# Self-attention output product of a perceiver layer, as twelve fp32r terms in place of four fp32 products

**Trace summary.** How to read it: one execution, slowest core, us unless ns; L and a number is a source line. 1 busy time by engine, 2 the same in 40 slices (tenths; PEclk the granted TensorE clock), 3 DMA queues, 4 the chain that set the end, 5 groups by cost and what they waited for, 6 DMA issues and landing times. The chain is left out here.

```text
span 1221.1 us, 30841 instructions
## 1 busy us (share of the span) xinstructions
PE 1172.8 (96%) x10336; PEld 975.3 (80%) x10336; DVE 910.4 (75%) x2060; ACT 544.9 (45%) x1721; POOL 607.3 (50%) x756
## 2 busy tenths in 40 slices
PE   6999999999999999999996799999999998999998
PEld 6868888888888787888864678878878787799998
DVE  5477787877878777878765787777777879766764
ACT  3444454444444444444442455454545555522221
POOL 0175665665666566665664544545544444412221
PEclk9999999999999999999998999999999998999999
DMA  9321111112111211121140200000000001000000
GB/s 340 119 68 56 56 62 58 52 52 69 53 52 52 66 56 53 53 69 52 52 156 1 104 1 1 1 2 2 1 2 1 1 1 36 1 1 18 17 17 19
DMA packets 26534, 57.21 MB, mean 47 GB/s; under 512 B 3136, under 2 KB 7616, under 8 KB 24768
## 3 DMA queue, kind: packets, MB, share of 16 engines
q1 hardware_dynamic: 26432, 55.96, 13.8%
HBM read 53.86 MB, written 2.10 MB: 46 GB/s over the span
## 5 line engine op out<-in xcount | busy, mean ns | idle before, releaser
L499 POOL TENSOR_TENSOR words<-words 128x384 f32<-128x384 f32 x128 | 131.2, 1025 | 225.0 <-DVE words L1201 225.0
L777 PE MATMUL ps<-rounded 128*128 128x256 f32 (+1 forms) x736 | 227.5, 309 | 4.0 <-DVE words L1305 1.9
L839 PEld LDWEIGHTS ps<-words 128*128 128x128 f32 x1536 | 183.3, 192 | 42.6 <-issue 32.9
L626 ACT ACTIVATE words<-ps,words 128x257 f32<-128x257 f32 x256 | 119.4, 472 | 211.6 <-DVE words L1184 211.6
L778 PE MATMUL ps<-rounded 128*128 128x256 f32 (+1 forms) x736 | 211.9, 288 | 0.0
L779 PE MATMUL ps<-rounded 128*128 128x256 f32 (+1 forms) x736 | 211.6, 288 | 0.0
L839 PE MATMUL ps<-words 128*128 (+1 forms) x1536 | 209.6, 285 | 0.0
L777 PEld LDWEIGHTS ps<-rounded 128*128 128x128 f32 x736 | 140.4, 191 | 14.9 <-issue 9.1
L778 PEld LDWEIGHTS ps<-rounded 128*128 128x128 f32 x736 | 140.7, 191 | 2.3
L779 PEld LDWEIGHTS ps<-rounded 128*128 128x128 f32 x736 | 140.5, 191 | 1.6
L1027 PE MATMUL ps<-words 128*128 128x256 f32 x512 | 125.8, 389 | 0.0
(11 more groups left out here) (109 smaller groups left out, 2433.7 us busy)
## 6 DMA issues: line engine op xcount, KB each, us to landing
words<-in_kvT SPq DMA_DIRECT2D x64, 257.0 KB, 2.7
words<-in_kvn SPq DMA_DIRECT2D x64, 256.0 KB, 2.8
words<-in_pairs SPq DMA_DIRECT2D x8, 1024.0 KB, 7.8
words<-in_x SPq DMA_DIRECT2D x2, 1024.0 KB, 9.7
words<-in_qS SPq DMA_DIRECT2D x1, 2048.0 KB, 10.0
words<-in_gu SPq DMA_DIRECT2D x2, 1024.0 KB, 11.0
words<-in_oS SPq DMA_DIRECT2D x1, 2048.0 KB, 7.7
out<-words SPq DMA_DIRECT2D x8, 256.0 KB, 2.1
```

The costliest lines, as they stand in the source:

```text
L499: nc.gpsimd.tensor_tensor(m1[:, i], m1[:, i], m2[:, i], ALU.add).then_inc(rope_added, 1)
L626: nc.scalar.activation(at[:, i, e], SC(t, p)[:, e], ACT.Exp, bias=nmax[:, i, e:e + 1], accum_out=rsum[:, i, e:e + 1]).then_inc(exp_done, 1)
L777: nc.tensor.matmul(o, wh, xh, start=first and j == 0, stop=False)
L839: last = nc.tensor.matmul(QB(i)[:, cols], A[:, kc, p, cols], hnT[:, kc, tok], start=kc == 0, stop=kc == KD - 1)
```

**Old kernel.**

| what | before |
|---|---|
| median of 3 runs | 1222.56 us |
| profiled execution, its time | 1222.94 us |
| its span | 1221.1 us |
| busy in the span: TensorE, VectorE, GpSimd, ScalarE | 1172.8, 910.4, 607.3, 544.9 us |
| busy from 875 to 925 us: TensorE, VectorE, ScalarE, GpSimd | 49.07, 38.73, 25.85, 23.94 us |
| granted TensorE clock there | 1.00 |

**Reference program.**

```python
x = x + cross_attention(layernorm(x), ctx_512)          # 16 heads, 257 context rows
x = x + self_attention(layernorm(x))                    # 32 query heads, 8 key heads, 64 wide, 32 tokens
x = x + ffn(layernorm(x))                               # silu(gate) * up, 1024 hidden
# self_attention, its end:
attn = softmax(where(causal, scores, min))
out = einsum('bhqk,bhkd->bhqd', attn, v)                # the contexts
out = out.transpose(0, 2, 1, 3).reshape(b, s, 32 * 64)
return out @ o_w.T                                      # the output product: 2048 -> 256
```

**Patch.** The contexts go from PSUM to SBUF as a rounded high part (ScalarE, one 128x512 copy, now behind the Exp) and a low part (VectorE subtracts the high part from PSUM). The output weights are split in the same way, once, in the first tile: GpSimd rounds, VectorE subtracts. The output product is then three fp32r terms for each of its four slices. The block-diagonal copies of all four batches are on ScalarE, in an order of columns that makes the context copy contiguous. To make room, the feed-forward weights lie elsewhere: the down weights are split in the last tile, the gate and up weights after its last query product, and the first two feed-forward steps come later among the last self-attention steps.

```diff
@@ feed-forward order
-            s_step(NF, 0, False, True, 0)
-            for j in range(2):
-                s_step(NF, j + 1, False, True, 0)
-                step(0, j, True, False, True, False)
-            for r in range(3, LAG):
+            for r in range(LAG - 1):
                 s_step(NF, r, False, True, 0)
+            step(0, 0, True, False, True, False)
+            s_step(NF, LAG - 1, False, True, 0)
+            step(0, 1, True, False, True, False)
@@ GpSimd, s_step
+                if cur and not prev and r >= 4:
+                    if r == 4:
+                        pool.wait_ge(ld_o, 16)
+                    four = slice(4 * r - 16, 4 * r - 12)
+                    nc.gpsimd.tensor_copy(WOH[0][:, four], WOS[:, four]).then_inc(wo_hi, 1)
@@ ScalarE, s_step
-                    for b in range(BD_ACT):
-                        last = nc.scalar.copy(bd[32 * b:32 * b + 32, 1 - g, :, 64 * b:64 * b + 64],
-                                              TRS[32 * b:32 * b + 32].rearrange("p (g c) -> p g c", g=4))
+                    for b in range(BT):
+                        dst = bd[32 * b:32 * b + 32, 1 - g].rearrange("p k (c b s) -> p k c b s", c=2, b=BT)[:, :, :, b]
+                        last = nc.scalar.copy(dst, TRS[32 * b:32 * b + 32].rearrange("p (k c s) -> p k c s", k=4, c=2))
                     last.then_inc(bd_act, 1)
-                if alive(r, 4, cur, prev):
-
-                    act.wait_ge(sav_done, n - 3)
-                    at_least(act, sproj_done, n - 4)
-                    for k in range(2):
-                        src = AVS[:, k * 256:(k + 1) * 256].rearrange("p (b c s) -> p b c s", b=BT, c=2)
-                        dst = ctxS[:, g, 2 * k:2 * k + 2].rearrange("p c (b s) -> p b c s", b=BT)
-                        last = nc.scalar.copy(dst, src)
-                    last.then_inc(sctx_evac, 1)
                 if alive(r, 2, cur, prev):
                     act.wait_ge(sshifted, n - 1)
                     nc.scalar.activation(sm[:, g], sm[:, g], ACT.Exp).then_inc(sexp_done, 1)
+                if alive(r, 4, cur, prev):
+
+                    act.wait_ge(sav_done, n - 3)
+                    at_least(act, sproj_done, n - 4)
+                    nc.scalar.copy(ctxH[:, g].rearrange("p k t -> p (k t)"), AVS).then_inc(sctx_evac, 1)
...
-                if is_tile(u, NF - 1) and r < 4:
+                if is_tile(u, NF - 1) and r in (0, 2):
+
+                    if r == 0:
+                        act.wait_ge(ld_d, 16)
+                    rows = slice(4 * (r // 2), 4 * (r // 2) + 4)
+                    nc.scalar.copy(WD[:, 0, rows], rD[:, rows]).then_inc(wd_hi, 1)
+                if not cur and r < 2:
 
                     if r == 0:
                         act.wait_ge(ld_f, 32)
-                    nc.scalar.copy(WGU[:, 0, r // 2, r % 2], rF[r // 2][:, r % 2]).then_inc(wf_hi, 1)
+                        act.wait_ge(sqk_done, 8 * NF)
+                    for k in range(2):
+                        nc.scalar.copy(WGU[0][:, r, k], rF[r][:, k]).then_inc(wf_hi, 1)
@@ TensorE, s_step
                     pe.wait_ge(bd_act, n - 3)
-                    pe.wait_ge(bd_dve, n - 3)
-                    at_least(pe, sctx_evac, n - 4)
+                    at_least(pe, sctx_lo, n - 4)
...
-                    pe.wait_ge(sctx_evac, n - 4)
+                    pe.wait_ge(sctx_lo, n - 4)
...
-                    for pr in range(4):
-                        last = nc.tensor.matmul(OPS[a], ctxS[:, 1 - g, pr], WOS[:, 4 * wm + pr],
-                                                start=wm == 0 and pr == 0, stop=wm == 3 and pr == 3)
+                    if not prev:
+                        pe.wait_ge(wo_lo, wm + 1)
+                    last = product(OPS[a], [(ctxH[:, 1 - g, pr], ctxL[1 - g][:, pr]) for pr in range(4)],
+                                   [(WOH[0][:, 4 * wm + pr], WOH[1][:, 4 * wm + pr]) for pr in range(4)],
+                                   first=wm == 0, last=wm == 3)
                     last.then_inc(sproj_done, 1)
@@ VectorE, s_step
+                if alive(r, 5, cur, prev):
+
+                    if r == 5 and not prev:
+                        dve.wait_ge(u_lo, 2)
+                    dve.wait_ge(sctx_evac, n - 4)
+                    nc.vector.tensor_tensor(ctxL[1 - g].rearrange("p k t -> p (k t)"), AVS,
+                                            ctxH[:, 1 - g].rearrange("p k t -> p (k t)"), ALU.subtract).then_inc(sctx_lo, 1)
                 if cur:
 
                     dve.wait_ge(sqk_done, n + 1)
...
-                if alive(r, 3, cur, prev):
-                    if r == 3 and not prev:
-                        dve.wait_ge(bd_zero, 1)
-                    dve.wait_ge(strans_done, n - 2)
-                    at_least(dve, sav_done, n - 4)
-                    for b in range(BD_ACT, BT):
-                        last = nc.vector.tensor_copy(bd[32 * b:32 * b + 32, 1 - g, :, 64 * b:64 * b + 64],
-                                                     TRS[32 * b:32 * b + 32].rearrange("p (g c) -> p g c", g=4))
-                    last.then_inc(bd_dve, 1)
...
+                if cur and not prev and r >= 4:
+
+                    dve.wait_ge(wo_hi, r - 3)
+                    four = slice(4 * r - 16, 4 * r - 12)
+                    nc.vector.tensor_tensor(WOH[1][:, four], WOS[:, four], WOH[0][:, four], ALU.subtract).then_inc(wo_lo, 1)
+                if is_tile(u, NF - 1) and r in (0, 2):
+
+                    dve.wait_ge(wd_hi, r // 2 + 1)
+                    rows = slice(4 * (r // 2), 4 * (r // 2) + 4)
+                    nc.vector.tensor_tensor(WD[:, 1, rows], rD[:, rows], WD[:, 0, rows], ALU.subtract).then_inc(wd_lo, 1)
+                if not cur and r in (1, 2):
+
+                    for k in range(2):
+                        dve.wait_ge(wf_hi, 2 * r - 1 + k)
+                        nc.vector.tensor_tensor(WGU[1][:, r - 1, k], rF[r - 1][:, k], WGU[0][:, r - 1, k],
+                                                ALU.subtract).then_inc(wf_lo, 1)
```

More of the change, by code:

```diff
@@ L37 @@
 SU = 4
-BD_ACT = 2
 HC = 8
@@ L70, in perceiver @@
         regions = {}
[L71 to L74, removed]
+        for start, end in ((0, W0), (W0, W1), (W1, U0), (U0, ARENA), (ARENA, WORDS)):
+            with nc.sbuf_tensor(f"rounded{start}", [P, end - start], F32R) as t:
+                regions[start, F32R] = end, t
             regions[start, F32] = end, ctx.enter_context(nc.sbuf_tensor(f"words{start}", [P, end - start], F32))
@@ L122, in perceiver @@
         hn = carve(2, D)
+        assert top[0] == 4928
         hnT = carve(KD, NTOK)
@@ L146, in perceiver @@
         rF0 = carve(2, HC * P)
-        rD = rF0.rearrange("p a b -> p (a b)").rearrange("p (h d) -> p h d", h=HC)
         top[0] = o0
@@ L196, in perceiver @@
         ctxT = place(top[0], XP, P)
-        ctxS = carve(2, 4, P)
+        ctxH = rplace(top[0], 2, 4, P)
+        top[0] += XP * P
+        hnT0 = 4928
+        ctxL = [rplace(hnT0 + i * NTOK, 4, P) for i in range(2)]
         rF = [rF0, carve(2, HC * P)]
@@ L204, in perceiver @@
         bd = carve(2, 4, BT * 64)
-        WD = rplace(ARENA, 2, HC, D)
-        WGU = rplace(ARENA + 4096, 2, KD, 2, HC * P)
+        WGU = [rplace(ARENA, KD, 2, HC * P), rplace(a0, KD, 2, HC * P)]
+        WOH = [rplace(ARENA + 4096, SC_PAIRS, D), rplace(o0, SC_PAIRS, D)]
+        WD = rplace(ARENA + 8192, 2, HC, D)
+        rD = place(ARENA + 8192 + HC * D, HC, D)
         hF = rplace(ARENA + 12288, 2, KD, 2 * FT)
@@ L284, in perceiver @@
         cx_evac = sem("cx_evac")
+        wo_hi = sem("wo_hi")
+        wo_lo = sem("wo_lo")
+        wd_hi = sem("wd_hi")
+        wd_lo = sem("wd_lo")
+        sctx_lo = sem("sctx_lo")
         w_hi = sem("w_hi")
@@ L302, in perceiver @@
         bd_act = sem("bd_act")
-        bd_dve = sem("bd_dve")
         sav_done = sem("sav_done")
@@ L458, in _ @@
             sp.dma_start(rF[0], a["gu"][:, 0]).then_inc(ld_f, 16)
+            sp.dma_start(rD, a["wd"]).then_inc(ld_d, 16)
             sp.wait_ge(op_done, NT)
@@ L462, in _ @@
             sp.dma_start(rF[1], a["gu"][:, 1]).then_inc(ld_f, 16)
-            sp.wait_ge(wf_lo, 2)
-            sp.dma_start(rD, a["wd"]).then_inc(ld_d, 16)
             ot = out.rearrange("b s d -> (b s) d").rearrange("(t p) d -> p t d", p=P)
@@ L701, in s_step @@
                     at_least(act, sav_done, n - 4)
-                    for b in range(BD_ACT):
-                        last = nc.scalar.copy(bd[32 * b:32 * b + 32, 1 - g, :, 64 * b:64 * b + 64],
-                                              TRS[32 * b:32 * b + 32].rearrange("p (g c) -> p g c", g=4))
+                    for b in range(BT):
+                        dst = bd[32 * b:32 * b + 32, 1 - g].rearrange("p k (c b s) -> p k c b s", c=2, b=BT)[:, :, :, b]
+                        last = nc.scalar.copy(dst, TRS[32 * b:32 * b + 32].rearrange("p (k c s) -> p k c s", k=4, c=2))
                     last.then_inc(bd_act, 1)
+                if alive(r, 2, cur, prev):
```

(26 more changed lines are left out.)

**Predicted.** The prediction took TensorE to set the pace in self-attention. It summed 31 - 12 - 3 - 2.5 + 2, about 16 us off, to 1206.5 us, 8 times in 10 between 1195 and 1217.

**After the run.** Change in run time: +1.4%.

The changed kernel takes 1240.19 us (median of 4 runs, 1236.51 to 1242.68) against 1221.21 us for the kernel before (1219.08 to 1222.88): a ratio of 1.0145, with a 95% interval of 1.0126 to 1.0164. It is slower, where 1206.5 us was forecast. The profiled execution has a span of 1236.3 us, 15.2 us more than the 1221.1 us of before.

What follows compares the result with a forecast made beforehand.

Steps and rivals of the forecast that it cites:

- Twelve terms of 0.12 us in place of 1.92 us save 0.48 us a step, 31 us in all.: Self-attention output product on TensorE: twelve fp32r terms take 1.44 us instead of 1.92, about 31 us over 64 steps.
- The context copy, moved behind the Exp, makes the key copies end 0.6 us later: ScalarE in self-attention: later key copies use up 0.6 us slack; TensorE waits about 0.4 us per step pair, some 12 us.
- VectorE trades two copies for one subtraction, so its load hardly changes.: VectorE in self-attention: two 32x256 copies give way to one subtraction of about 0.69 us, load nearly unchanged.
- TensorE waits some 3 us at the start for the split of the output weights.: At the start VectorE splits the output weights in four pieces of about 1.36 us; TensorE waits some 3 us.
- The tail loses the 2.5 us that its steps would gain.: At the end, gate and up weights split late and feed-forward steps come later, losing the last steps' 2.5 us gain.
- Two fewer casts in the last tile give back about 2 us.: In the last tile, two fewer casts were to give back about 2 us.
- The strongest way to a slower kernel, 1238 us.: Context passes ScalarE, then VectorE; their queues hold TensorE 0.7 us every step, ending near 1238 us; slower given 0.07.

Runs made afterwards that it cites:

- the lighter tail: Changed kernel with all five last self-attention steps before the first feed-forward step and only 128 of 1024 gate and up weight columns split there: 1230.73 us, ratio 1.0067.

**Why the prediction was wrong.**

The main cause of the slower kernel: in the steady steps of self-attention TensorE came to wait for ScalarE's key copies, and the wait took back all that the cheaper output product gained. The weight splits at the start and the end, with nothing left to pay for them, then added 10.6 and 8.5 us. With two of ScalarE's four 32x256 key copies left out, and nothing else changed, the changed kernel went from 1240.2 to 1221.2 us, and 48 steady steps, six of the eight tiles, took 277.7 us in place of 293.5; before the change they took 292.8. So the product was worth 15.1 us there, and the wait cost 15.8. With the roundings of the output weights one step earlier the kernel took 1233.4 us. With the gate and up weights split in an eighth of their columns and the late self-attention steps all ahead of the feed-forward steps it took 1230.7 us. No run joined the three.

Point by point:

- *Twelve terms of 0.12 us in place of 1.92 us save 0.48 us a step, 31 us in all.* Mis-sized. Behind the fp32 context products the first fp32r term stands on the chain at 0.32 us, and only the others at 0.12 us. The distance between the same two events fell from 1.95 to 1.63 us: 0.32 us a step, about 20 us in 64 steps. The Trainium skill ("FP8 and Floating Point Precision", section "TensorE Precision Notes") says that a true fp32 product takes four passes through the array; if a reduced term is one pass, which the page does not say, three terms for each product save a quarter, an estimate of 0.48 us of 1.92. The trace gives a sixth, 0.32 us of 1.95: most terms cost a quarter of a product's 0.48 us (1.92 / 4), but the first one behind fp32 products does not.
- *The context copy, moved behind the Exp, makes the key copies end 0.6 us later; that uses up their slack of 0.6 us, TensorE comes 0.48 us earlier, and so it waits about 0.4 us in each pair of steps, 12 us in all.* That a wait on the key copies would come was right. The reason for the delay and the size of the slack were wrong. The context copies stood ahead of the Exp and the key copies before the change too. ScalarE's row from the first block-diagonal copy to the end of the key copies, and the distance from odd to even scores, in a pair of steps with a value product:

  | kernel | row, us | odd to even, us |
  |---|---|---|
  | before | 4.58 | 6.05 |
  | before, all four block-diagonal copies on ScalarE | 5.06 | 6.40 |
  | changed | 5.14 | 6.47 |
  | changed, two of the block-diagonal copies on VectorE | 4.89 | 6.21 |
  | changed, context copy behind the key copies | 4.53 | 5.85 |
  | changed, half of the key copies left out | 4.31 | 5.74 |

  The delay was 0.56 us. The block-diagonal copies, which the forecast did not count, make 0.48 us of delay by themselves in the kernel before, and that kernel took 1230.6 us against 1223.0. With two of them back on VectorE and the context copy left behind the Exp the row is 0.31 us longer than before, though there the Exp waits for the softmax work of GpSimd, and VectorE has more to do; that kernel took 1248.2 us. So the two moves do not add, and that the delay came out near 0.6 us is luck. The slack was read from one step in which TensorE had a gap: 0.93 us was taken off for it, but that pair took 1.20 us longer than its neighbours (7.25 against 6.05). In an ordinary pair the key copies ended 0.39 us ahead of the scores (895.08 to 895.47), and 0.24 us lie between the two even where TensorE waits (893.13 to 893.37), so about 0.15 us was free, not 0.6. With these three numbers the wait comes to 0.56 + 0.32 - 0.15 = 0.73 us, which is what it measures (6.47 less 5.74).
- *VectorE trades two copies for one subtraction, so its load hardly changes.* Right: 37.32 busy us in the 50 us from 875, against 38.73. It did not hold the steady steps. It did hold them when the context copy was put behind the key copies: TensorE's wait for the key copies fell from 9.0 to 1.3 us in 200 us, the subtraction came late, and the time stayed at 1240.1 us.
- *TensorE waits some 3 us at the start for the split of the output weights.* Wrong by a wait that was left out. The four subtractions cost 1.23 us each, near the 1.36 us forecast, but VectorE waited 10.6 us for the roundings on GpSimd, because each stood last in a GpSimd step that itself ended with work waiting for VectorE. The stretch took 28.0 us instead of 17.5. One step of lead for the roundings took 7.9 us of it away. Part of it is the clock: its mean from 690 to 730 us was 0.91, and 1.00 with the lead. After TensorE had stood still for 4.24 us, work that takes 3.12 us at the full clock took 5.70 us, so an estimate of the clock's share is 2.6 us.
- *The tail loses the 2.5 us that its steps would gain.* Too little. TensorE waited 8.2 us there. 6.8 us of it were for the subtraction of the contexts, which on VectorE came behind the split of the gate and up weights, behind the layer norm whose copies stood behind ScalarE's part of that split, and at last behind the first feed-forward step, which itself needs TensorE; 1.4 us were for GpSimd. From the last scores to the end it took 166.1 us, 157.6 before, and 159.7 with the lighter tail.
- *Two fewer casts in the last tile give back about 2 us.* Not shown: 4.2 us came back from the start of the last tile to the last scores, but these steps have the cheaper product too, and no run told the two apart.
- *The strongest way to a slower kernel, 1238 us.* The time was met by chance and by another road: VectorE's subtraction held TensorE only at the start and the end, not 0.7 us in every step.

That ScalarE was busy for only 25.85 of 50 us before said nothing of this row. The Trainium skill ("Perfetto Trace Analysis", section "Optimizing Scalar/DVE Operations") says that where VectorE is saturated, handing work to ScalarE may make sense. That was not the case here: VectorE was busy for 38.73 of 50 us, TensorE waited for it 1.9 us in 200, and the hand-over alone cost 7.6 us, because the copies joined a row whose end TensorE needs.

**What to carry to other kernels.**

Before work moves to an idle engine, write down the row of dependent instructions in that engine's queue between two events of the bottleneck engine, and compare its length with what the bottleneck does meanwhile *after* its own speed-up; a mean busy share says nothing about it. A one-off preparation that passes through two engines belongs a step ahead of its consumer in the first engine's queue, or each waits for the other's whole step. Price a replaced instruction by the distance between the same two events on either side of it, not by its own share of the chain.

**What the runs showed that was not expected.**

TensorE's first fp32r term behind the fp32 context products starts 0.22 us before the second one (888.90 to 889.12 us), while the others follow at 0.12 us; behind the four fp32 output products it was 0.31 us (911.72 to 912.03). Two moves that each made ScalarE's row longer, by 0.48 us and, with more work on VectorE, by 0.31 us, made it 0.56 us longer together. And the row on ScalarE was so finely balanced that taking 0.82 us out of every second step was worth 19 us, 1.5% of the kernel, while taking 0.74 us out of every step in another place of the row, at VectorE's cost, made it 8 us slower.
